# Two gates worked out over five row tiles at once, or over four tiles and then one

**Profiler page.** The page is one execution under the profiler, slowest core; times in us unless marked ns, Lnnn a source line. Parts: engine busy times, 40 slices in busy tenths (PEclk is TensorE's granted clock), DMA queues, the critical chain, the costliest instruction groups (busy, mean ns, idle before and its releaser), DMA issues.

```text
span 1154.5 us, 11857 instructions
## 1 busy us (share of the span) xinstructions
PE 1003.5 (87%) x4204; PEld 662.7 (57%) x4204; DVE 785.5 (68%) x1315; ACT 325.6 (28%) x569; POOL 358.2 (31%) x321
## 2 busy tenths in 40 slices
PE   6779988999989998999896987999859748888888
PEld 6655487644475444744463435776547427777754
DVE  8994496534587566954435377998878659998742
ACT  5682264311400123022013111321114204333411
POOL 4471800000020102001000116777777614343300
PEclk9989995999999999999897897999989867888999
DMA  9997020021410024001120325333333295422001
GB/s 293 307 309 237 0 100 1 1 90 37 153 37 0 1 90 136 1 0 53 45 109 1 118 44 156 93 95 103 100 93 93 61 416 202 178 90 78 19 1 45
DMA packets 65314, 115.08 MB, mean 100 GB/s; under 512 B 11393, under 2 KB 43393, under 8 KB 63341
## 3 DMA queue, kind: packets, MB, share of 16 engines
q1 hardware_dynamic: 56301, 93.08, 23.8%
q0 software_dynamic: 8960, 21.31, 6.5%
HBM read 85.88 MB, written 28.49 MB: 99 GB/s over the span
## 4 chain that ended last, share of the span: by engine, by line
PE 47%; DVE 25%; POOL 11%; issue 8%; DMA 7%; ACT 1%; DVEq 0%; SPq 0%; POOLq 0%
PE ps L713 19%; PE ps L849 8%; POOL arena L657 6%; PE ps L722 5%; DMA pairs<-arena,pairi 5%; DVE arena L1530 4%; PE ps L705 4%; POOL pairs L667 4%; DVE arena L1869 3%; PE ps L747 2%; DMA arena<-pairs 2%; PE ps L899 2%; PE ps L1050 2%; PE ps L1025 2%; PE ps L785 2%
## 5 line engine op out<-in xcount | busy, mean ns | idle before, releaser
L713 PE MATMUL ps<-arena 128*125 128x512 f32 x400 | 179.1, 603 | 0.0
L586 POOL TENSOR_TENSOR small<-small 125x1 f32<-125x1 f32 x50 | 33.0, 661 | 441.5 <-DVE small L1344 441.5
L705 PE MATMUL ps<-ident,arena 125*128 125x125 f32 (+3 forms) x545 | 85.5, 299 | 54.2 <-DVE small L1869 17.3
L713 PE MATMUL ps<-arena,xnT 128*125 128x512 f32 x280 | 127.6, 614 | 4.2 <-DVE x L1782 4.2
L713 PEld LDWEIGHTS ps<-arena 128*125 128x125 f32 x400 | 75.2, 192 | 89.0 <-issue 89.0
L705 PEld LDWEIGHTS ps<-ident,arena 125*128 125x128 f32 (+3 forms) x545 | 73.8, 176 | 86.2 <-issue 41.4
L932 PE MATMUL ps<-ex_low,high 125*125 125x512 f32 x400 | 108.5, 419 | 0.0
L1208 ACT ACTIVATE arena<-ps,cols 128x125 f32<-128x125 f32 x120 | 43.2, 465 | 214.6 <-PE ps L705 214.6
L667 POOL DMA_INDIRECT pairs<-arena,pairi x80 | 88.7, 1109 | 25.5 <-issue 25.5
L713 PEld LDWEIGHTS ps<-arena,xnT 128*125 128x125 f32 x280 | 54.1, 195 | 70.8 <-issue 70.3
L688 POOL TENSOR_TENSOR arena<-arena,counts 125x625 f32<-125x625 f32 x40 | 57.9, 1448 | 104.1 <-ACT arena L1313 104.1
(11 more groups left out here) (214 smaller groups left out, 1771.5 us busy)
## 6 DMA issues: line engine op xcount, KB each, us to landing
pairs<-fill SPq DMA_DIRECT2D x10, 2500.0 KB, 22.1
arena<-pairs SPq DMA_DIRECT2D x5, 2500.0 KB, 11.2
arena<-pairs SPq DMA_DIRECT2D x10, 1250.0 KB, 6.2
arena<-in_mw SPq DMA_DIRECT2D x6, 2048.0 KB, 8.4
arena<-in_rows SPq DMA_DIRECT2D x16, 250.0 KB
arena<-in_qkv_w SPq DMA_DIRECT2D x1, 3072.0 KB
arena<-in_cw SPq DMA_DIRECT2D x3, 1024.0 KB, 5.5
arena<-in_w_qkvT SPq DMA_DIRECT2D x1, 3072.0 KB
```

The costliest lines, as they stand in the source:

```text
L705: last = pe.transpose(slot[0:n, at:at + rows], src, ident[0:rows, 0:rows])
L713: last = mm(slot[0:m, lo:hi], lhsT_of(k), rhs_of(k)[:, lo:hi], start=(k == 0), stop=(k == ks - 1))
```

**Old kernel.**

- median of 3 runs: 1159.93 us (1158.28 to 1166.69)
- the profiled execution's own time: 1156.4 us
- its span, first to last instruction: 1154.5 us
- PE busy: 1003.5 us (87% of the span)
- DVE busy: 785.5 us (68%)
- ACT busy: 325.6 us (28%)
- mean granted TensorE clock: 0.925 of full

**Reference program.**

```
def _L0_ffn_ref(x, Wg, W1, b1, W2, b2):
    probs = jax.nn.softmax(jnp.einsum('btd,de->bte', x, Wg), axis=-1)
    top_p, _top_i = jax.lax.top_k(probs, 2)
    top_p = top_p / jnp.sum(top_p, axis=-1, keepdims=True)
    for i in range(2):
        w_in = x * top_p[..., i:i + 1]
        h = jax.nn.gelu(jnp.einsum('btd,edf->ebtf', w_in, W1) + b1[:, None, None, :], approximate=False)
        out = out + jnp.einsum('ebtf,efd->btd', h, W2) + b2_sum

def _L1_ffn_ref(x, Wg, bg, W1, b1, W2, b2, Ws1, bs1, Ws2, bs2):
    weights, selected = jax.lax.top_k(jnp.einsum('sbd,de->sbe', x, Wg) + bg, 2)
    weights = jax.nn.softmax(weights.astype(jnp.float32), axis=-1)
    comb = jnp.einsum('sbk,sbke->sbe', weights, jax.nn.one_hot(selected, 8))
    h = jax.nn.relu(jnp.einsum('sbd,edf->sbef', x, W1) + b1)
    out = jnp.einsum('sbe,sbed->sbd', comb, jnp.einsum('sbef,efd->sbed', h, W2) + b2)
    return out + 0.5 * (jax.nn.relu(x @ Ws1 + bs1) @ Ws2 + bs2)
```

**Patch.**

`two_weights` takes a group number: group 0 is tiles 0 to 3, group 1 is tile 4. In f0 VectorE reads tiles 0 to 3, works out group 0's weights, makes the scaled inputs of tiles 0 and 1, then reads tile 4, adds the GELUs of tiles 0 and 1, works out group 1's weights and makes the inputs of tiles 2, 3 and 4. ScalarE's second exponential stands behind the GELUs of tiles 0 and 1. In f1 VectorE does the same with `g1` (`g1_of(0)`, `g1_of(1)`, then `f1_in(4)`, then group 1's weights); the places are made into floats tile by tile; ScalarE's second exponential stands behind the copy of transposed tile 0. TensorE's, GpSimd's and SyncE's programs are as before.

```diff
--- before.py
+++ after.py
@@ -52,6 +52,7 @@
 HALF = 2 * ((N + 3) // 4)
 PACK = 4096.0
 CHUNKS = [(0, 3), (3, 6), (6, 10)]
+GATES = [(0, NT - 1), (NT - 1, NT)]
 TURNED_LAG = 1
 SUM_LAG = 2
 NORM_LAG = 3
@@ -1217,9 +1218,12 @@
 
 
             xn_turned(1)
-            act.wait_ge(sig("f0_gap"), 1)
-            act.activation(p12[:, 0, :], p12[:, 1, :], ACT.Exp).then_inc(sig("f0_exp"), 1)
-            for i in range(NT):
+            for i in range(NT):
+                for n, (lo, hi) in enumerate(GATES):
+                    if i == (0, 2)[n]:
+                        act.wait_ge(sig("f0_gap"), n + 1)
+                        act.activation(p12[:, 0, lo:hi], p12[:, 1, lo:hi], ACT.Exp)\
+                            .then_inc(sig("f0_exp"), 1)
                 act.wait_ge(sig("f0_in"), 2 * i + 1)
                 act.activation(fg1[:, i, :], fg1[:, i, :], ACT.Gelu).then_inc(sig("f0_gelu"), 1)
                 act.wait_ge(sig("f0_in"), 2 * i + 2)
@@ -1315,9 +1319,12 @@
 
 
             xn_turned(3)
-            act.wait_ge(sig("f1_gap"), 1)
-            act.activation(p12[:, 0, :], p12[:, 1, :], ACT.Exp).then_inc(sig("f1_exp"), 1)
-            for i in range(NT):
+            for i in range(NT):
+                for n, (lo, hi) in enumerate(GATES):
+                    if i == (0, 1)[n]:
+                        act.wait_ge(sig("f1_gap"), n + 1)
+                        act.activation(p12[:, 0, lo:hi], p12[:, 1, lo:hi], ACT.Exp)\
+                            .then_inc(sig("f1_exp"), 1)
                 if i >= 2:
                     ring.wait_filled(act, ("f1o", i - 2))
                 slot = ring.wait_filled(act, ("f1T", i))
@@ -1661,38 +1668,50 @@
 
             v.wait_ge(sig("f0_loaded"), 64)
             v.wait_ge(sig("ones_ready"), 2)
-            for i in range(NT):
+            def f0_in(i):
                 slot = ring.wait_filled(v, ("f0", i))
                 at = across_banks(WP).start
                 st.did(v.tensor_copy(lg8[:, i, :], slot[0:P, at + D:at + D + H]))
                 st.wait()
                 st.did(v.max(top8[:, i, :], lg8[:, i, :]))
                 ring.emptied(v.tensor_copy(fh[:, i, :], slot[0:P, at:at + D]), ("f0", i))
-            st.wait()
-
-            def two_weights(gap, exp):
-
-                TT(p12[:, 1, :], top8[:, :, 1], top8[:, :, 0], ALU.subtract)\
+
+            def two_weights(gap, exp, n):
+
+                t = slice(*GATES[n])
+                st.wait()
+                TT(p12[:, 1, t], top8[:, t, 1], top8[:, t, 0], ALU.subtract)\
                     .then_inc(sig(gap), 1)
-                v.wait_ge(sig(exp), 1)
-                st.did(TS(p12[:, 2, :], p12[:, 0, :], 1.0, None, ALU.add))
-                st.wait()
-                st.did(v.reciprocal(p12[:, 2, :], p12[:, 2, :]))
-                st.wait()
-                st.did(TT(p12[:, 0, :], p12[:, 0, :], p12[:, 2, :], ALU.mult))
-                st.wait()
+                v.wait_ge(sig(exp), n + 1)
+                st.did(TS(p12[:, 2, t], p12[:, 0, t], 1.0, None, ALU.add))
+                st.wait()
+                st.did(v.reciprocal(p12[:, 2, t], p12[:, 2, t]))
+                st.wait()
+                st.did(TT(p12[:, 0, t], p12[:, 0, t], p12[:, 2, t], ALU.mult))
+                st.wait()
+
+            def fg_in(i):
+                ring.wait_emptied(v, ("f0", i))
+                for n, t in ((2, fg1), (0, fg2)):
+                    STT(out=t[:, i, :], in0=fh[:, i, :], scalar=p12[:, n, i:i + 1],
+                        in1=f0b1r, op0=ALU.mult, op1=ALU.add).then_inc(sig("f0_in"), 1)
 
             def fg_sum(i):
                 v.wait_ge(sig("f0_gelu"), 2 * (i + 1))
                 TT(fg1[:, i, :], fg1[:, i, :], fg2[:, i, :], ALU.add).then_inc(sig("fg_ready"), 1)
 
-            two_weights("f0_gap", "f0_exp")
-            ring.wait_emptied(v, ("f0", NT - 1))
-            for i in range(NT):
-                for n, t in ((2, fg1), (0, fg2)):
-                    STT(out=t[:, i, :], in0=fh[:, i, :], scalar=p12[:, n, i:i + 1],
-                        in1=f0b1r, op0=ALU.mult, op1=ALU.add).then_inc(sig("f0_in"), 1)
-                if i:
+            for i in range(NT - 1):
+                f0_in(i)
+            two_weights("f0_gap", "f0_exp", 0)
+            fg_in(0)
+            fg_in(1)
+            f0_in(NT - 1)
+            fg_sum(0)
+            fg_sum(1)
+            two_weights("f0_gap", "f0_exp", 1)
+            for i in range(2, NT):
+                fg_in(i)
+                if i > 2:
                     fg_sum(i - 1)
             fg_sum(NT - 1)
             for i in range(NT):
@@ -1905,7 +1924,7 @@
 
 
             v.wait_ge(sig("f1_loaded"), 64)
-            for i in range(NT):
+            def f1_in(i):
                 slot = ring.wait_filled(v, ("f1", i))
                 at = across_banks(WP).start
                 ring.emptied(TT(g1[:, i, 0:WX], slot[0:P, at:at + WX], f1r, ALU.add), ("f1", i))
@@ -1915,10 +1934,10 @@
                 st.did(v.max(top8[:, i, :], lg8[:, i, :]))
                 st.wait()
                 st.did(v.max_index(idx8[:, i, :], top8[:, i, :], lg8[:, i, :]))
-            st.wait()
-            st.did(v.tensor_copy(idf8, idx8))
-            two_weights("f1_gap", "f1_exp")
-            for i in range(NT):
+                st.wait()
+                st.did(v.tensor_copy(idf8[:, i, :], idx8[:, i, :]))
+
+            def g1_of(i):
                 comb = g1[:, i, WX - H:WX]
                 st.did(TS(comb, io8, idf8[:, i, 1:2], p12[:, 0, i:i + 1], ALU.is_equal, ALU.mult))
                 st.did(TS(lg8[:, i, :], io8, idf8[:, i, 0:1], p12[:, 2, i:i + 1],
@@ -1931,6 +1950,16 @@
                 h3 = g1[:, i, 0:D].rearrange("p (h e) -> p h e", h=H)
                 STT(out=h3, in0=h3, scalar=0.0, in1=comb.unsqueeze(2).to_broadcast([P, H, HD]),
                     op0=ALU.max, op1=ALU.mult).then_inc(sig("g1_ready"), 1)
+
+            for i in range(NT - 1):
+                f1_in(i)
+            two_weights("f1_gap", "f1_exp", 0)
+            g1_of(0)
+            g1_of(1)
+            f1_in(NT - 1)
+            two_weights("f1_gap", "f1_exp", 1)
+            for i in range(2, NT):
+                g1_of(i)
             for i in range(NT):
                 add_to_x(("f1o", i), i)
 
```

**Forecast.** Most stages were taken as bound by TensorE's products, the rest by short hand-overs in which TensorE stands still. Gains of 2.2 (f0) and 5.4 (f1) sum to 7.6 us off the 1159.93 median: 1152.3, range 1147 to 1157.

**Effect.** New time over old: 0.9921, so faster.

The changed kernel has a median of 1151.09 us (20 runs, 1144.28 to 1157.12), the kernel before 1161.03 (20 runs, 1152.31 to 1167.51 but for one stray run). The ratio is 0.9921, with a 95% interval of 0.9900 to 0.9943: 9.2 us less, between 6.6 and 11.6. The forecast was 1152.3, with 7.6 us less. The profiled execution's span fell by 8.4 us, from 1154.5 to 1146.1.

The account below looks back on a forecast made before the run.

Parts of the forecast that it names:

- f0's order: f0, tile 3's read to the last GELU: four scaled inputs leave VectorE's path, the overrun joins it; 2.2 us gained.
- The table loads: ScalarE in f0: both added loads hidden, 0.29 and 0.15 us to spare, cost nothing; rival that they show, 1153.9, chance 0.08.
- The early transposes: f0: transposes of tiles 0 and 1 move up 3.2 us, worth nothing since product 0 needs ScalarE's copy.
- The clock on f0's first product: f0's first output product stays wholly at the low clock, eight matmuls in 6.57 us; early-rise rival 3.1 more, chance 0.04.
- f1's order: f1's hand-over: the second transpose, on the chain ahead of the first output product, comes 3.99 us sooner.
- 1.38 of clock: f1: full clock saves 0.55 on transposes and 0.83 on the first product; rival that it falls, 1153.7, chance 0.20.
- Tile 2 in f1: f1: VectorE's rows of tile 2 ready at 1126.06, TensorE wants them at 1126.92; 0.86 us to spare.
- the stage behind f0: Products after f0: f0's gain passes through; rival that waiting for weights swallows 2.2 us, 1154.5, chance 0.10.
- both mechanisms: The shortened hand-overs in f0, 2.2 us, and f1, 5.4 us including clock.

**Why the prediction was right.**

- *f0's order*, forecast 2.2: 2.23 in the first pair of profiles, 2.24 in the second. The steps stand as worked out: the four inputs overrun TensorE's last product by 0.5 us, which tile 4's read waits (forecast 0.59), two sums lie on the path, and four inputs have left it.
- *The table loads*, costed at nothing: right, with 0.2 and 0.1 us to spare against the 0.29 and 0.15 worked out. Where they have no cover they cost their 1.28 each and nothing more; the drain that the Trainium skill adds ("ScalarE: Activation LUTs", section "What ACT_TABLE_LOAD costs") is seen in no row here, neither in the earlier trace rows nor in the run with two more loads.
- *The early transposes*, costed as worth nothing because the copies stand behind the last GELU: shown in the trace by moving the copies alone, which brought the first product forward by 5.9 us.
- *The clock on f0's first product*, taken as low throughout: nearly so. Eight matmuls took 6.57, 6.54 and 6.52 us in kernels with f0 as before and 5.98 to 6.23 with this split, so 0.45 that the sum left out.
- *f1's order*, forecast 3.99 to the second transpose, and 1.38 of clock: 5.38 together, as worked out. The prediction's account of the clock was off in one point: it fell after the 4.27 us wait, ahead of the second transpose, and not in it. And its part is small in the one profiled execution. In four profiles of kernels with f1 as before, its first product took 4.27, 4.80, 5.86 and 5.87 us, 5.20 in the mean, against 3.44 with f1 cut at tile 4 (3.67 with the cut at tile 3). That is some 0.9 us more than the one profiled execution showed.
- *Tile 2 in f1*, 0.86 to spare: 0.96 (1123.85 - 1122.89).
- *What the sum missed*: the stage behind f0. I forecast that the gain passes through it unchanged. It took 36.9 us in three profiles with f0 as before and 34.35 to 35.05 in four with this split, 2.1 less in the mean. It is the clock: the same 80 matmuls take 34.35 when none falls to the low level. What sets how much of it falls there stays open. It isn't the order of f0's work alone: the kernel before with two more loads took 34.35, and the same split f0 took 34.35 and 34.95 to 35.05. Nor is it the time at which f0's output ends, counted from tile 3's read: 42.6 us in the kernel before and in the changed kernel with two more loads, with 36.91 and 35.30 behind it.

With these, the profiles give 2.23 + 0.45 + 2.1 + 6.3 (4.54 of f1's order with its transposes and 1.76 of its first product) = 11 us in the mean, where the runs measured 9.2 (6.6 to 11.6). The forecast of 7.6 was right in both mechanisms, and short by clock: some 0.9 in f1, 2.1 behind f0, 0.45 in f0.

That the total came so near is in part luck. In the first pair of profiles the 1.9 us gained behind f0, which the sum left out, were nearly lost again (1.6) on the way to f1, where both programs are alike. And the halves timed alone divide otherwise than forecast: f0 gave 3.4 to 10.7 us, more than its 2.2; f1 gave between 6.3 less and 1.9 more, which holds its 5.4 and has the 6.3 of the profiles at its edge.

**What to carry to other kernels.**

Where a step gathers all tiles for one small operation (a gate, a scale), cut it so that most tiles' part runs under the work that makes the last tile, and cost it by what stays behind that last tile. Then look at what the freed work queues behind: moving two copies ahead of six GELUs brought f0's first output product forward by 5.9 us in the trace, more than the split's 2.2 (by time, 0.9900 and 0.9921 can't be told apart), and the earlier cut in both gates with early copies gave 0.9816 (0.9771 to 0.9861), and 0.9862 (0.9822 to 0.9901) with the load moved ahead as well. Price a change in a hand-over by several profiles of the kernel before, for the clock behind a wait can add another amount in each (f1's first product took 4.27 to 5.87 us).

**What the runs showed that was not expected.**

The clock behind a hand-over can repeat so well that it looks like a property of f0's program, and isn't one. The stage behind f0 cost 36.91, 36.90 and 36.89 us in three executions of two kernels, and 34.35 in one with f0's hand-over 2 us longer; the split f0 gave 35.05, 34.98 and 34.95, and then 34.35 in a kernel that differs from the changed one only in f1. The way from f0's first output product to tile 3's read in f1, where the two kernels' programs are alike, took 495.0 and 504.0 us in two profiles of the kernel before, and 494.4 and 493.6 in two of the changed one: of the 12.9 us between the two spans of the kernel before, 9.1 lie in this stretch and not in the gates. That is what makes 2 us of change hard to time.
